# One gated cross-attention and feed-forward block: where the feed-forward weights are prepared, and in which order two branches stand

**Trace summary.** The page is one execution under the profiler, slowest core; times in us unless marked ns, Lnnn a source line. Parts: engine busy times, 40 slices in busy tenths (PEclk is TensorE's granted clock), DMA queues, the critical chain, the costliest instruction groups (busy, mean ns, idle before and its releaser), DMA issues.

```text
span 261.8 us, 6738 instructions
## 1 busy us (share of the span) xinstructions
PE 206.6 (79%) x2388; PEld 162.0 (62%) x2388; DVE 172.0 (66%) x523; ACT 152.8 (58%) x284; POOL 133.0 (51%) x165
## 2 busy tenths in 40 slices
PE   3652966866700899989998999899999999886794
PEld 2441644544500777777777778687877877675784
DVE  2664163787080349795977788687959798576563
ACT  1122477676620378666856775687578767753371
POOL 5043079325929535464728382836375465444472
PEclk9995779596865599999999999999999999999799
DMA  7897505053500050616051605332351405010011
GB/s 235 248 341 170 123 0 123 0 42 82 120 1 3 4 123 0 72 50 160 0 120 21 140 5 115 64 96 49 72 124 44 80 3 123 0 43 1 3 40 40
DMA packets 44021, 20.15 MB, mean 77 GB/s; under 512 B 36384, under 2 KB 41440, under 8 KB 43872
## 3 DMA queue, kind: packets, MB, share of 16 engines
q1 hardware_dynamic: 44000, 19.87, 32.9%
HBM read 9.38 MB, written 2.10 MB: 44 GB/s over the span
## 4 chain that ended last, share of the span: by engine, by line
PE 40%; DVE 27%; issue 10%; POOL 9%; ACT 5%; DMA 5%; SPq 1%; DVEq 1%; POOLq 0%; ACTq 0%
PE bank L1130 10%; PE bank L1225 9%; PE bank L1203 8%; PE pv_ps L1112 7%; DVE silu L918 3%; POOL whole L460 3%; PE score_ps L1093 3%; DMA k_stack<-qk_parts 3%; POOL gu_lo L462 3%; ACT probs L549 3%; DVE hidden L933 2%; DVE sums L842 2%; PE bank L1185 1%; ACT squares L583 1%; POOL qk_parts L411 1%
## 5 line engine op out<-in xcount | busy, mean ns | idle before, releaser
L549 ACT ACTIVATE probs<-score_ps 128x1024 f32<-128x1024 f32 x64 | 64.6, 1023 | 9.7 <-PE score_ps L1093 9.3
L1203 PE MATMUL bank<-x_hi,gu_hi 128*128 128x256 f32 (+1 forms) x192 | 49.4, 294 | 14.4 <-issue 12.9
L451 POOL TENSOR_TENSOR qk_unit<-qk_raw,root_y 128x512 f32<-128x512 f32 x16 | 18.2, 1140 | 78.9 <-DVE root_y L742 78.9
L1112 PE MATMUL pv_ps<-probs,v_blocks 128*32 128x128 f32 x1024 | 43.4, 290 | 13.2 <-ACT probs L549 13.2
L1203 PE MATMUL bank<-x_lo,gu_hi 128*128 128x256 f32 (+1 forms) x192 | 47.5, 284 | 0.0
L1203 PEld LDWEIGHTS bank<-x_hi,gu_hi 128*128 128x128 f32 (+1 forms) x192 | 35.4, 184 | 18.1 <-issue 15.5
L419 POOL TENSOR_TENSOR h_lo<-hidden,h_hi 128x256 fp32r<-128x256 f32 (+1 forms) x48 | 37.3, 788 | 17.5 <-ACT h_hi L633 16.6
L1130 PE MATMUL bank<-w,xc 128*128 128x256 f32 x128 | 41.0, 474 | 5.5 <-DMA w<-qkv_dram 4.4
L622 ACT ACTIVATE tanh_g<-bank,half_gate 128x256 f32<-128x256 f32 (+1 forms) x48 | 22.7, 474 | 29.2 <-PE bank L1203 27.4
L1112 PEld LDWEIGHTS pv_ps<-probs,v_blocks 128*32 128x32 f32 x1024 | 25.3, 113 | 23.2 <-ACT probs L549 14.3
L1130 PEld LDWEIGHTS bank<-w,xc 128*128 128x128 f32 x128 | 28.6, 236 | 14.3 <-issue 7.3
(11 more groups left out here) (93 smaller groups left out, 349.2 us busy)
## 6 DMA issues: line engine op xcount, KB each, us to landing
xc<-turned_dram SPq DMA_DIRECT2D x16, 256.0 KB, 2.9
out_dram<-x_all SPq DMA_DIRECT2D x16, 128.0 KB, 1.9
x_all<-x_dram SPq DMA_DIRECT2D x1, 1536.0 KB, 10.6
gu_int<-gate_up_dram SPq DMA_DIRECT2D x1, 1280.0 KB, 5.9
w<-qkv_dram SPq DMA_DIRECT2D x3, 256.0 KB, 3.4
dn_int<-down_w_dram SPq DMA_DIRECT2D x1, 640.0 KB, 7.1
x_all<-x_dram SPq DMA_DIRECT2D x1, 384.0 KB, 5.1
q_stack<-qk_parts SPq DMA_TRANSPOSE x16, 3.2
```

The lines of the kernel that those rows point to most:

```text
L451: nc.gpsimd.tensor_tensor(qk_unit[:], qk_raw[:], root_y[:, 0:2 * H].unsqueeze(2).to_broadcast([P, 2 * H, HD]), ALU.mult).then_inc(unit_rea ...
L549: nc.scalar.activation(probs[:, t % 2, :], score_ps[t % 2][:].rearrange("p h n -> p (h n)"), ACT.Exp, scale=float(HD) ** 0.5 / UNIT ** 2). ...
L1112: last = nc.tensor.matmul(pv_ps[BLOCK * quadrant:BLOCK * (quadrant + 1), region * P:(region + 1) * P], v_blocks[:, e, h * BLOCK:(h + 1) * ...
L1203: last = nc.tensor.matmul(bank[k][0:r, a * TOK:(a + 1) * TOK], w[:, j, a, c, 0:r], xx[:, c, :], start=(n == 1), stop=(n == (4 if wide_weig ...
```

**Starting point.**

| | us |
|---|---|
| time, median of 3 runs | 264.18 (264.0 to 264.33) |
| time of the profiled execution | 263.58 |
| its span | 261.8 |
| PE busy | 206.6 (79%) |
| PE weight loads | 162.0 (62%) |
| DVE busy | 172.0 (66%) |
| ACT busy | 152.8 (58%) |
| POOL busy | 133.0 (51%) |

**Reference program.**

```python
def _L0_xattn_ref(x, context, Wq, Wk, Wv):        # 32 heads of 8 columns
    q = x @ Wq.T; k_raw = context @ Wk.T; v_raw = context @ Wv.T
    ...                                            # k and v interleaved, split by head
    q = _rmsnorm(q); k = _rmsnorm(k)
    attn = softmax(einsum('bhnd,bhmd->bhnm', q, k) * HEAD_DIM ** -0.5)
    return einsum('bhnm,bhmd->bhnd', attn, v)      # heads side by side

def _qlinear(x, wq, scale):
    W = (wq.astype(float32) - 128.0) * scale[:, None]
    return einsum('bsd,hd->bsh', x, W)

x = x + tanh(g_xattn[0]) * _L0_xattn_ref(_layernorm(x), ctx_2048, Wq, Wk, Wv)
y = _layernorm(x)
x = x + tanh(g_ffn[0]) * _qlinear(silu(_qlinear(y, wq_gate, s_gate)) * _qlinear(y, wq_up, s_up), wq_down, s_down)
```

**Patch.** Four things change.

1. ACT no longer converts weights. DVE does, in one instruction per chunk (`tensor_scalar`, subtract 128, int32 in, float32r out): chunks 0 and 1 in iteration -1 ahead of `qk_upper(p, 1)`, chunk 2 behind it, chunks 3 to 5 and the down weights (four instructions over `DOWN_PARTS`) at the end of `begin(0)`.
2. POOL no longer makes the lower parts. DVE does, in one `scalar_tensor_tensor` per chunk instead of two POOL instructions: chunks 0 and 1 in iteration 0 behind `qk_upper(p, 0)`, 2 and 3 behind `qk_upper(p, 1)`, 4 and 5 in iteration 1 behind `qk_upper(p, 0)`, the four down parts in iteration 1 behind `qk_double(p, 2)`, which there stands ahead of the gates. In iteration 0 the statistics of the `x` tiles 10 to 15 move behind `qk_double(p, 2)`.
3. The weight test is made in the first iteration: ACT squares the weights in iteration -1 behind `copy_qk(p, 1)`; DVE's two reductions stand in `begin(0)`, with three conversions between them; SP issues the row's DMA in iteration 0 behind `stacks(p, 0)`. SP issues the DMA of the `x` tiles 4 to 15 at the end of iteration -1.
4. The narrow side of PE's branch stands first.

```diff
-            sp.dma_start(x_all[:, 4:B, :], x[4:B].rearrange("b p d -> p b d")).then_inc(x_loaded[2], 16)
...
+            def load_widest():
+                sp.wait_ge(w_max_steps, 1)
+                sp.dma_start(weight_max_row[:], weight_max[:, 6:7]).then_inc(w_max_row_loaded, 16)
             def iteration(p):
                 stacks(p, 0)
+                if p == 0:
+                    load_widest()
                 if 3 <= p < PAIRS:
                     store(p - 3)
                 load_rows(p, 1)
                 stacks(p, 1)
                 load_rows(p, 0)
-                if p == 1:
-                    sp.wait_ge(w_max_steps, 1)
-                    sp.dma_start(weight_max_row[:], weight_max[:, 6:7]).then_inc(w_max_row_loaded, 16)
+                if p == FIRST:
+                    sp.dma_start(x_all[:, 4:B, :], x[4:B].rearrange("b p d -> p b d")).then_inc(x_loaded[2], 16)
...  (POOL: lower_gate_up and lower_down, with their calls, removed)
...  (ACT: convert_gate_up and convert_down, with their calls, removed)
-                early(0, convert_gate_up, 3)
-                early(1, square_weights, 4)
-                early(1, square_weights, 5)
+                if isinstance(p, int) and p == FIRST:
+                    act.wait_ge(rest_zeroed, 1)
+                    for i in range(6):
+                        square_weights(i)
...  (DVE)
+            def convert_gate_up(j):
+                if j == 0:
+                    dve.wait_ge(ffn_w_loaded[0], 16 * 2)
+                source = gu_int[:, j] if j < NJ - 1 else gu_int_rest[:]
+                nc.vector.tensor_scalar(gu_hi[:, j, :, :, 0:rows(j)], source, ZERO_POINT, None,
+                                        ALU.subtract).then_inc(gu_hi_ready, 1)
+            def convert_down():
+                dve.wait_ge(ffn_w_loaded[1], 16 * 2)
+                dve.wait_ge(rest_zeroed, 1)
+                for j0, j1, r in DOWN_PARTS:
+                    nc.vector.tensor_scalar(dn_hi[0:r, j0:j1, :], dn_int[0:r, j0:j1, :], ZERO_POINT, None,
+                                            ALU.subtract).then_inc(dn_hi_ready, 1)
+            def lower_gate_up(j):
+                source = gu_int[:, j] if j < NJ - 1 else gu_int_rest[:]
+                dve.wait_ge(gu_hi_ready, j + 1)
+                nc.vector.scalar_tensor_tensor(out=gu_lo[:, j, :, :, 0:rows(j)], in0=source, scalar=-ZERO_POINT,
+                                               in1=gu_hi[:, j, :, :, 0:rows(j)].bitcast(F32), op0=ALU.add,
+                                               op1=ALU.subtract).then_inc(lo_ready, 1)
...  (lower_down(i): the same over DOWN_PARTS)
                 statistics2(p, 0)
+                if isinstance(p, int) and p == 0:
+                    widest_weight()
+                    for j in (3, 4, 5):
+                        convert_gate_up(j)
+                    any_wide_weight()
+                    convert_down()
...
                 qk_upper(p, 0)
+                if second:
+                    lower_gate_up(0)
+                    lower_gate_up(1)
+                if third:
+                    lower_gate_up(4)
+                    lower_gate_up(5)
...
                 normalize2(p, 1)
+                if first:
+                    convert_gate_up(0)
+                    convert_gate_up(1)
                 qk_upper(p, 1)
+                if first:
+                    convert_gate_up(2)
                 if second:
-                    x_statistics(2, 10, B)
-                    x_means(3)
-                if isinstance(p, int) and p == 1:
-                    widest_weight()
-                    any_wide_weight()
+                    lower_gate_up(2)
+                    lower_gate_up(3)
+                if third:
+                    qk_double(p, 2)
+                    for i in range(4):
+                        lower_down(i)
                 gate(p, 1, 0)
                 up(p, 1, 0)
                 gate(p, 1, 1)
                 up(p, 1, 1)
-                qk_double(p, 2)
+                if not third:
+                    qk_double(p, 2)
+                if second:
+                    x_statistics(2, 10, B)
+                    x_means(3)
                 begin(p + 1)
...  (PE)
-            with pe.If_ne(any_wide, 0):
+            with pe.If_eq(any_wide, 0):
+                first_chunks(1, False)
+                run(pe, lambda p: iteration(p, False), FIRST_STEADY)
+            with pe.Else():
                 first_chunks(1, True)
                 run(pe, lambda p: iteration(p, True), FIRST_STEADY)
-            with pe.Else():
-                first_chunks(1, False)
-                run(pe, lambda p: iteration(p, False), FIRST_STEADY)
```

More of the change, by code:

```diff
@@ L142, in build_program @@
         dn_int = sb("dn_int", [P, NJ, D], I32)
-        whole = sb("whole", [P, 2 * D])
         gu_hi = sb("gu_hi", [P, NJ, 2, KC, P], F32R)
@@ L452, in qk_norm @@
                                         ALU.mult).then_inc(unit_ready, 1)
[L454 to L476, removed]
             def split_chunks(p, q, chunks):
@@ L506, in _ @@
         def _(act):
[L507 to L513, removed]
-                                     bias=minus_zero_point[:]).then_inc(gu_hi_ready, 1)
-            def convert_down():
-                act.wait_ge(ffn_w_loaded[1], 16 * 2)
-                act.wait_ge(rest_zeroed, 1)
-                nc.scalar.activation(dn_hi[:, 0:NJ - 1, :], dn_int[:, 0:NJ - 1, :], ACT.Identity,
-                                     bias=minus_zero_point[:]).then_inc(dn_hi_ready, 1)
-                nc.scalar.activation(dn_hi[0:LAST, NJ - 1, :], dn_int[0:LAST, NJ - 1, :], ACT.Identity,
-                                     bias=minus_zero_point[0:LAST, :]).then_inc(dn_hi_ready, 1)
             def square_weights(i):
@@ L661, in iteration @@
             def iteration(p):
-                def early(q, work, *args):
-                    if isinstance(p, int) and p == q:
-                        work(*args)
                 square(p, 0)
@@ L670, in iteration @@
                 copy_qk(p, 0)
-                early(0, convert_gate_up, 0)
-                early(1, square_weights, 0)
                 if not (isinstance(p, int) and p == PAIRS + 1):
@@ L678, in iteration @@
                 upper(p, 2, 2)
-                early(0, convert_gate_up, 1)
-                early(1, square_weights, 1)
                 tanh_chunk(p, 2, 4)
@@ L686, in iteration @@
                 exp_octet(p, 1, 0)
-                early(0, convert_gate_up, 2)
-                early(1, square_weights, 2)
-                early(1, square_weights, 3)
                 tanh_chunk(p, 2, 5)
@@ L706, in iteration @@
                 drain_y(p, 0)
-                early(0, convert_gate_up, 4)
-                early(0, convert_gate_up, 5)
                 exp_octet(p, 1, 3)
-                early(0, convert_down)
                 drain_y(p, 1)
@@ L1001, in iteration @@
                 second = isinstance(p, int) and p == FIRST + 1
+                third = isinstance(p, int) and p == 1
                 sum_squares(p, 0)
```

20 lines of the change are left out of this document (12 added, 8 removed).

**Forecast.** PE bounds the settled part; the start is bound by a chain through POOL's weight work, DVE, the flag's DMA and PE's branch. -13.0 at the start + 0.2 at the end = -12.8, so 264.18 becomes 251.4 us; range 248.8 to 255.0.

**After the run.** Change in run time: -5.5%.

The changed kernel takes 249.66 us (median; 248.89 to 250.2) against 264.09 (263.96 to 264.33): ratio 0.945, 95% interval 0.942 to 0.948, or 14.4 us less. Forecast were 251.4 and a range of 248.8 to 255.0. The profiled execution took 250.01 us with a span of 248.2, 13.6 under the span before. Lines of the code moved: PE's feed-forward matmul L1203 is L1206 now, the projection L1130 is L1133, the addition L428 is L433, DVE's sum L842 is L790; DVE's new conversion is L923, its lowerings L938 (gate and up) and L946 (down).

The account below looks back on a forecast made before the run.

Parts of the forecast that it names:

- Who sets the start: Start of the run: not PE's but a chain through POOL's weight work, DVE, the flag's DMA and PE's 4.63 us issue.
- The sum of tile 2, +1.9: DVE behind the flag's wait and down conversions: sum of tile 2 starts at 33.2 instead of 31.31, 1.9 us later.
- Durations on DVE: DVE's 512-column instructions: conversions 0.42 us (0.69 the other end), lowerings 0.69 us, four lower down parts 2.2 us.
- The additions: POOL's additions to `x`: iteration 0 at 44.5 instead of 46.05, iteration 1 at 67.8, free of POOL's weight work.
- the ladder: The start recomputed as times on the old trace's clock, from iteration -1 to the projection behind the first chunks.
- Branch: PE's chunk 0 in iteration 1: starts at 72.1 instead of 85.65, -13.5 us, if load and branch cost under 2.7.
- Rival A: PE's branch still stalls 4.63 us because the load, not the jump, costs: 252.7 us; chance 0.12.
- The join: PE's projection behind the first chunks, iteration 1: 79.8 against 92.9, -13.1 us, waiting for the bank DVE's gates free.
- Rival B: DVE bounds more heavily: slower conversions, lowerings waiting out POOL instructions, later flag row; +2.8 us, 254.2 us; chance 0.2.
- C: Rival: DVE's lowerings run in POOL's shadow without holding it; -2.5 us, 248.9 us; chance 0.12.
- D: Rival: DVE slow on int32 sources with float32r results, 2.2 us a lowering, slower than before: 267 us; chance 0.03.
- E: Rival: PE waits for something that stays, not the flag's chain; only the branch's 4.63 us gained: 259.8 us; chance 0.03.

Follow-up runs that it names:

- the last version but one: Changed kernel with all six gate and up lowerings in begin(0) and the flag's two reductions in DVE's wait for iteration 0's addition: 244.85 us, ratio 0.932.
- the last version: Changed kernel with the edits of the last version but one, and the four down lowerings behind the first two gates of iteration 1: 244.18 us, ratio 0.926.

**Why the prediction was right, step by step.**

**Who sets the start.** Right: with POOL's pairs gone the chain is DVE's, from the wait for the row on. DVE's wait taken away shortened the start by 2.25 us and the span by 2.4. Lowerings put back on POOL lengthened the start by 8.1 us and the rest by 3.2 more, a second effect that the prediction doesn't have.

**The sum of tile 2, +1.9.** It started at 33.33, forecast 33.2, and that is luck, for reasons that cancel. The two conversions were not in the way: the doubling came at 25.23 as before, not 0.8 us later. Conversion 0 got ahead of POOL (21.61 against 21.77) and POOL's `qk_unit` took 1.19 us instead of 1.07. What I had at nothing, the late rows of `x`, cost 1.0: SP needed 2.34 us for the key transpose at 27.09 instead of 1.33. With the rows early the sum was 0.7 us sooner. That sits within the bound of 2 us that I gave, at a place where I took 0.

**Durations on DVE.** Conversions of 128x512: 0.42 us, as taken. Lowerings: the four down ones 1.95 against 2.2 forecast. Beside POOL they are longer; by line (ns min/median/max):

```profile
L923 DVE TENSOR_SCALAR gu_hi<-gu_int x5: 415/419/1301, 21.6 to 26.1; 128x512 fp32r<-128x512 int32 x5
```

```profile
L938 DVE SCALAR_TENSOR_TENSOR gu_lo<-gu_int,gu_hi x5: 678/1561/1637, 37.0 to 61.9; 128x512 fp32r<-128x512 int32 x5
```

0.68 where DVE began ahead of POOL (at 50.48, POOL at 50.63), 1.56 to 1.64 elsewhere in iterations 0 and 1. The two at 36.98 last 3.12 us together; POOL worked beside them from 36.41 (1.58 us, where `qk_unit` took 1.07 in the old trace) and from 38.14 (1.42 us, where `split_qk` took 1.16). The Trainium skill (SBUF — State Buffer, Who interferes with whom) has DVE and POOL take turns on a shared port, each for the whole of an instruction. The trace agrees in that all four are longer than alone, and in that the one that began first at 50.48 kept its 0.68 us while POOL's took 1.53. With all six in the gap of begin(0), POOL idle, they took 3.5 us instead of 8.3; the same lines of the last version but one:

```profile
L938 DVE SCALAR_TENSOR_TENSOR gu_lo<-gu_int,gu_hi 128x512 fp32r<-128x512 int32 x5 | 3.1, 673 | 0.0
...
L938 DVE SCALAR_TENSOR_TENSOR gu_lo<-gu_int_rest,gu_hi 128x256 fp32r<-128x256 int32 x1 | 0.4, 405 | 0.0
```

**The additions.** 44.18 and 66.46, forecast 44.5 and 67.8. Here the ladder lost most of what it lost: the reciprocals were due at 56.6 and 66.8 and came at 55.82 and 65.48. Two terms were too dear. The pair behind `qk_upper(0, 1)` with POOL's split between cost 2.2, not 2.4 plus 0.2. By the run without lowerings 1.4 of these are not the lowerings': DVE waits 1.27 us for POOL's split there, because the doubling now precedes the batch statistics. The pair itself costs 0.8. And from one reciprocal to the next I added 0.7 to the old distance, though DVE's own 0.4 us wait for the keys and the slow copies beside POOL's pairs (L867, 795 ns at most) went with the old order: the distance grew by 0.23 (9.66 against 9.43). Without the lowerings it is 8.92, so the pair itself did cost 0.7, as taken. With the 0.3 us by which the first addition was early, the sum is 1.3 us.

**Branch.** Chunk 0 at 71.36, forecast 72.1, held by `x_lo` and not by the branch. The load that I couldn't split is 1.05 us; under my 2.7. Rival A is ruled out: the jump and not the load was the cost. The Trainium skill (Runtime: NRT & Kernel Launch, Instruction fetch mechanics) has a taken branch out of the engine's instruction window wait for a fetch. The runs agree in that the stall moved to the jump over the wide side: PE's drain is 3.4 us later behind its last matmul than with the wide side first, and nobody waits for it. That a fetch is what takes the time, no run here shows. I had charged 0.2.

**The join.** -13.1 forecast, -14.56 measured. DVE's gates came at 77.30 instead of 78.7 and PE waited 0.32 us for the bank, as the prediction has it (DVE the later by 0.4). The 1.4 us are, within 0.2, the 1.3 of the reciprocals and 0.25 of the down parts. The half clock was to be gone or halved: it is down to the 3.7 us of the two chunks.

**Sum.** -14.56 + 1.0 for the end = -13.6 on the profiled span, -14.4 in the medians, forecast -12.8 (the prediction's -13.1 and 0.2 make -12.9). The step that was mis-sized is DVE's ladder in iterations 0 and 1, by 1.5 us; the end was off the other way, by a longer half-clock stretch. The span behind the projection grew by 0.96 us, just inside the 1 us that would have counted against the prediction. The prediction also takes 0.5 us for a change that can be told from none; the intervals here are 0.006 to 0.011 of the ratio wide, 1.6 to 3 us.

Rival B (+2.8 over the forecast) is out as a time, though its mechanism shows: two lowerings beside POOL took 3.12 us instead of 1.36, but most of that lay in DVE's wait for POOL's split, and against the run without lowerings the doubling was only 0.7 us later. C's time (248.9) is nearer to the 249.66 than the forecast is, though not by its mechanism: the lowerings did hold POOL. D is out by 0.68 us a lowering on an int32 source, E by the 14.4 us.

**What to carry to other kernels.**

Setup work that an engine does in order stands in front of the next critical instruction of that engine, and its price shows only when the wait that covered it is shortened: here neither the branch (4.1 us alone) nor the lowerings (4.4 us alone) nor the rest without the lowerings (1.3 us) tells of the 14.4 together. Put such work where DVE idles and POOL does too, and read a flag at the last place that needs it, not where its DMA is issued: that was worth 4.8 us more. Let the side of a branch that is taken follow it directly. No run has DVE's conversions, ACT's early squares or the later batch statistics alone, so what each is worth by itself stays open.

**What the runs showed of the hardware.**

A taken jump to PE's other side costs 3.6 us (4.63 against 1.05 behind the same flag), and 3.4 us at the end of the queue. A DMA transpose's issue on SP goes from 1.33 to between 1.57 and 2.76 us when 1.5 MB of plain loads have just been issued ahead of it. A two-input DVE instruction of 512 columns goes from 0.68 to 1.6 us beside POOL. PE's first two chunks took 3.7 us at a granted clock of 0.55 after 2.18 us dry, and 2.1 us at 1.00 in the run without lowerings, after 1.35 us dry; after 1.66 us dry, in the last version, the clock there was 0.53. One program's executions differ by 1.3 us in time and by 0.921 to 0.938 in mean clock; the profiled one had a stretch at 0.53 some 15 us before its end.
